# Row squares of tiles 8 to 11 on VectorE, two tiles projected earlier, and statistics of the last two tiles in common

**Profile.** How to read it: one execution, slowest core, us unless ns; L and a number is a source line. 1 busy time by engine, 2 the same in 40 slices (tenths; PEclk the granted TensorE clock), 3 DMA queues, 4 the chain that set the end, 5 groups by cost and what they waited for, 6 DMA issues and landing times.

```text
span 559.3 us, 15655 instructions; the slowest of 8 cores (553.6 to 559.3 us)
## 1 busy us (share of the span) xinstructions
PE 516.8 (92%) x5740; PEld 244.9 (44%) x5740; DVE 337.1 (60%) x723; ACT 348.2 (62%) x438; POOL 118.6 (21%) x166
## 2 busy tenths in 40 slices
PE   1989999999999989999999999999899899989973
PEld 0556644444444444433444444344344444435531
DVE  0113358553468886764677758634678854675874
ACT  0210055565555774577878767876877998897434
POOL 9400013543344232243110101010000100110020
PEclk9999999899999998999999999999999999989977
DMA  7999876538755227766510413141000510400101
GB/s 103 154 162 166 172 110 93 93 74 149 159 120 130 42 50 184 131 95 172 114 40 20 141 56 56 38 156 32 13 21 11 172 21 20 164 21 19 44 38 77
DMA packets 32055, 50.76 MB, mean 91 GB/s; under 512 B 10988, under 2 KB 13292, under 8 KB 31980
## 3 DMA queue, kind: packets, MB, share of 16 engines
q0 software_dynamic: 14976, 31.46, 32.4%
q1 hardware_dynamic: 17004, 18.29, 10.8%
HBM read 60.92 MB, written 8.52 MB: 124 GB/s over the span
## 4 chain that ended last, share of the span: by engine, by line
PE 76%; DMA 9%; ACT 5%; issue 4%; DVE 4%; POOL 2%; DVEq 0%; ACTq 0%; POOLq 0%
PE fb L1178 37%; PE ps L1285 13%; PE ob L1316 9%; PE zb L1360 5%; PE ps L1178 4%; DMA slot<-xT 4%; ACT u L1422 4%; PE zb L1316 3%; DMA wr<-wk 2%; DMA x<-x_tok 2%; PE ob L1178 2%; PE ob L1360 1%; PE fb L1248 1%; PE zb L1178 1%; DMA wr<-wq 1%
## 5 line engine op out<-in xcount | busy, mean ns | idle before, releaser
L1422 ACT ACTIVATE u<-ps 128x1024 f16<-128x1024 f32 (+2 forms) x288 | 266.0, 978 | 119.3 <-PE ps L1285 119.0
L1285 PE MATMUL ps<-qT,kT 64*128 64x256 f16 (+3 forms) x864 | 95.5, 303 | 7.8 <-ACT u L1422 7.5
L1316 PE MATMUL ob<-u,vx 128*64 128x256 f16 (+3 forms) x624 | 82.6, 321 | 0.4 <-ACT osb L1429 0.3
L1178 PE MATMUL fb<-slot,wr 128*64 128x512 f16 x512 | 71.0, 388 | 2.1 <-DVE vsum L1525 2.1
L1533 DVE SCALAR_TENSOR_TENSOR u<-u,cst_sb 128x256 f16<-128x256 f16 (+1 forms) x88 | 57.5, 662 | 22.6 <-ACT u L1422 22.1
L1098 POOL TENSOR_TENSOR osb<-osb,vsum 128x512 f32<-128x512 f32 (+1 forms) x37 | 32.2, 870 | 172.1 <-DVE osb L1544 124.6
L1178 PE MATMUL fb<-wo_sb,slot 128*64 128x512 f16 x464 | 62.4, 381 | 1.1 <-POOL slot L1106 1.1
L1178 PE MATMUL fb<-wf_sb,xqT 128*64 128x512 f16 x448 | 57.2, 380 | 0.6 <-DVE x L1704 0.6
L1285 PEld LDWEIGHTS ps<-qT,kT 64*128 64x128 f16 x864 | 26.2, 94 | 72.0 <-issue 71.3
L1178 PE MATMUL fb<-wv_sb,slot 128*64 128x512 f16 x416 | 52.7, 380 | 1.4 <-DVE x L1596 1.4
L1316 PEld LDWEIGHTS ob<-u,vx 128*64 128x64 f16 x624 | 29.3, 109 | 39.1 <-issue 27.8
(11 more groups left out here) (157 smaller groups left out, 613.3 us busy)
## 6 DMA issues: line engine op xcount, KB each, us to landing
x<-x_tok POOLq DMA_DIRECT2D x16, 512.0 KB, 4.8
out<-x SPq DMA_DIRECT2D x16, 512.0 KB, 3.1
rzb<-zscr SPq DMA_DIRECT2D x48, 128.0 KB, 3.3
slot<-xT POOLq DMA_DIRECT2D x16, 256.0 KB, 19.0
wr<-wk POOLq DMA_DIRECT2D x16, 256.0 KB, 4.6
wr<-wq POOLq DMA_DIRECT2D x16, 256.0 KB, 4.7
wk_sb<-wk POOLq DMA_DIRECT2D x8, 256.0 KB, 14.2
wv_sb<-wv POOLq DMA_DIRECT2D x8, 256.0 KB, 32.1
```

Of the source, the lines that this page charges most:

```text
L1178: m = tensor.matmul(bk[r:r + 64, :], src[:, at + r: at + r + 64], moving, start=start, stop=stop, tile_position=(0, r))
L1285: m = tensor.matmul(pt[:, ab * 512 + col: ab * 512 + col + w], kT[r:r + 64, p * T + kt * 128: p * T + (kt + 1) * 128], qT[r:r + 64, at + q ...
L1316: m = tensor.matmul(bank[r:r + 64, qo:qo + w], vx[:, at:at + 64], u[:, ab * 512 + col: ab * 512 + col + w], start=(i == 0 and j == 0), sto ...
L1422: scalar.activation(dst, src, AF.Square, bias=RSQRT2, scale=RSQRT2).then_inc(s_square, 1)
```

**Timings so far.**

- measured, median of 3: 561.34 us (558.5 to 637.4)
- the profiled execution: 560.83 us, span of its slowest core 559.3 us
- spans of the 8 cores: 553.6 to 559.3 us
- TensorE busy: 516.8 us (92%)
- ScalarE busy: 348.2 us (62%)
- VectorE busy: 337.1 us (60%)
- GpSimd busy: 118.6 us (21%)
- row squares on ScalarE (L1435): 32, mean 1062 ns, 34.0 us
- score products waiting for ScalarE, 330 to 520 us: 7.5 us, 15 times, longest 1.2 us

**Task.**

```python
# hidden_states (8, 2048, 1024); 16 heads of 64; layer norm without weights, eps 1e-5
def attn(x):
    q, k, v = proj(Wq) * 64 ** -0.5, proj(Wk), proj(Wv)      # per head
    s = einsum('bhqd,bhkd->bhqk', q, k)
    a = where(causal, 1.0 + s + 0.5 * s * s, 0.0)
    o = einsum('bhqk,bhkd->bhqd', a, v) / (sum(a, -1) + 1e-6)
    return merge_heads(o) @ Wo.T

def ffn(x):                                                  # per row of x
    x_scale = maximum(amax(abs(x)), 1e-6) / 127.0
    x_q = clip(round(x / x_scale), -128, 127)                # int8
    return (x_q @ weight_q.T) * x_scale * weight_scale + bias

x = layernorm(x + attn(x))
x = layernorm(x + ffn(x))
```

**Change tried.** The two sums of squares of tiles 8 to 11 are made on VectorE, by a multiplication of the tile with itself with an accumulator. In the list of posts, the output projections of tiles 12 and 13 stand ahead of the feed-forward of 10 and 11, and `AHEAD` goes from 6 to 10. Tiles 14 and 15 get moments and scales in common, as all other pairs (their second statistics stay apart), and their bias is added on VectorE in place, no longer by a scaled copy on ScalarE and an addition on GpSimd.

```diff
-AHEAD = 6
+AHEAD = 10
+ROWS_V = range(8, 12)
...
-            if of[0] < NT - 2:
-                put("vector", ready, 1.3, 2, ("bias",) + of)
+            put("vector", ready, 1.3, 2, ("bias",) + of)
...
     for t0 in range(0, NT, 2):
         two = (t0, t0 + 1)
-        posts += [out_proj(t, half) for t in two for half in range(2)] + [turn(t) for t in two]
+        last = [out_proj(t, half) for t in (NT - 4, NT - 3) for half in range(2)] if t0 == NT - 6 else []
+        if t0 != NT - 4:
+            posts += [out_proj(t, half) for t in two for half in range(2)]
+        posts += [turn(t) for t in two] + last
         posts += [ffn(t, half) for t in two for half in range(2)]
...
-    pairs = [(t, t + 1) for t in range(0, NT - 2, 2)] + [(NT - 2,), (NT - 1,)]
-    pair_of = {t: pr for pr in pairs for t in pr}
+    pair_of = {t: (t // 2 * 2, t // 2 * 2 + 1) for t in range(NT)}
+    pair2_of = {t: (t,) if t >= NT - 2 else pair_of[t] for t in range(NT)}
...
-            put("scalar", s[1], 1.25, 1, ("square1", t), one)
+            if t in ROWS_V:
+                put("vector", s[1], 1.4, u, ("square1_v", t), one)
+            else:
+                put("scalar", s[1], 1.25, 1, ("square1", t), one)
...
     def moments1(a, b, ready):
         u = 0 if a >= NT - 2 else 2
-        put("vector", ready, 1.75 if b - a == 2 else 1.4, u, ("moments1", a, b),
+        put("vector", ready, 1.75, u, ("moments1", a, b),
             lambda t: put("scalar", t, 0.35, 0, ("root1", a, b),
-                          lambda t: put("vector", t, 1.9 if b - a == 2 else 1.4, u, ("scales", a, b),
-                                        lambda t: [scaled(k, t) for k in range(a, b)])))
-
-    def scaled(k, t):
-        quantize(k, t)
-        if k >= NT - 2:
-            put("scalar", max(t, at.get(("stored", k - 2), t + 3.0)), 1.1, 2, ("scaled", k),
-                lambda t: put("gpsimd", t, 2.6, 0, ("bias_g", k), lambda t: at.update({("bias", k): t})))
+                          lambda t: put("vector", t, 1.9, u, ("scales", a, b),
+                                        lambda t: [quantize(k, t) for k in range(a, b)])))
...
-            put("scalar", s[1], 1.25, 1, ("square2", t), lambda r: together("m2", t, r, moments2))
+            if t in ROWS_V:
+                put("vector", s[1], 1.4, 2, ("square2_v", t), lambda r: together("m2", t, r, moments2))
+            else:
+                put("scalar", s[1], 1.25, 1, ("square2", t), lambda r: together("m2", t, r, moments2))
...
+        def rows_squared(t, out, kind):
+
+            lane.wait_ge(*((s_resid1, both("resid1", t)) if kind == 1 else (s_resid2, both("resid2", t))))
+            lane.wait_ge(s_squares_v, squares[0])
+            xt = x1[t % NX1]
+            vector.scalar_tensor_tensor(junk_v[:, :], xt[:, :], 1.0, xt[:, :], ALU.mult, ALU.mult,
+                                        accum_out=out(t, t + 1)).then_inc(s_squares_v, 1)
+            squares[0] += 1
...
-            if t >= NT - 2:
-                lane.wait_ge(s_bias_g, nth["bias_g", t])
-                yh = x1[(t - 2) % NX1][:, half * 512:(half + 1) * 512]
-            else:
-                lane.wait_ge(s_bias, nth["bias", t])
-                yh = xh
-            vector.scalar_tensor_tensor(xh, bk, 1.0, yh, ALU.mult, ALU.add,
+            lane.wait_ge(s_bias, nth["bias", t])
+            vector.scalar_tensor_tensor(xh, bk, 1.0, xh, ALU.mult, ALU.add,
                                         accum_out=(S2b if half else S2a)(t, t + 1)).then_inc(s_resid2, 1)
```

More of the change, by code:

```diff
@@ L568, in plan @@
     o.buffer, o.zsum_of = {}, {}
-    pairs = [(t, t + 1) for t in range(0, NT - 2, 2)] + [(NT - 2,), (NT - 1,)]
-    pair_of = {t: pr for pr in pairs for t in pr}
+    pair_of = {t: (t // 2 * 2, t // 2 * 2 + 1) for t in range(NT)}
+    pair2_of = {t: (t,) if t >= NT - 2 else pair_of[t] for t in range(NT)}
     seen = {}
     def together(kind, t, ready, fn):
-        pr = pair_of[t]
+        pr = (pair_of if kind == "m1" else pair2_of)[t]
         s = seen.setdefault((kind, pr), [0, 0.0])
@@ L750, in plan @@
     o.groups, o.group_of, o.tiles, o.ring_order = groups, group_of, tiles, ring_order
-    o.pair_of, o.at, o.end = pair_of, at, pe["now"]
+    o.pair_of, o.pair2_of, o.at, o.end = pair_of, pair2_of, at, pe["now"]
     return o
@@ L827, in build_nc @@
     stat = sb("stat", 16 * NT, F32)
-    junk = sb("junk", D, I8)
+    junk, junk_v = sb("junk", D, I8), sb("junk_v", D, I8)
     tri2, ident = cst[:, 0:256], cst[:, 256:384]
@@ L866, in build_nc @@
     s_spill, s_last, s_unroot = sem("spill"), sem("last"), sem("unroot")
-    s_scaled, s_final_a, s_bias_g = sem("scaled"), sem("final_a"), sem("bias_g")
+    s_final_a = sem("final_a")
     s_zconst, s_eps, s_invert, s_norm_v, s_resid1, s_highest, s_lowest, s_chain, s_moments1, s_spread1 = (
@@ L873, in build_nc @@
         sem("moments2"), sem("final"))
+    s_squares_v = sem("squares_v")
     s_add, s_norm_g = sem("add"), sem("norm_g")
@@ L922, in spill_wait, with squared_wait @@
             lane.wait_ge(s_spill_a, nth["spill_a", kk])
+    def squared_wait(lane, which, t):
+        if t in ROWS_V:
+            made = [w for w in o.vector if w[0] in ("square1_v", "square2_v")]
+            lane.wait_ge(s_squares_v, made.index((which + "_v", t)) + 1)
+        else:
+            lane.wait_ge(s_square1 if which == "square1" else s_square2, nth[which, t])
     def place_of(kk):
@@ L1112, in gpsimd_program @@
                 add(item[1])
[L1113 to L1118, removed]
             else:
@@ L1461, in scalar_program @@
                 scalar.activation(D1(a, b), D1(a, b), AF.Sqrt, bias=c_eps).then_inc(s_root2, 1)
[L1462 to L1467, removed]
             elif item[0] == "final_a":
@@ L1470, in scalar_program @@
                 xt = x1[t % NX1][:, 512 if t == NT - 1 else 0:]
-                lane.wait_ge(s_unroot, nth[("unroot", o.pair_of[t][0], o.pair_of[t][-1] + 1)])
+                lane.wait_ge(s_unroot, nth[("unroot", o.pair2_of[t][0], o.pair2_of[t][-1] + 1)])
                 scalar.activation(xt, xt, AF.Identity, bias=MSQ(t, t + 1),
@@ L1597, in resid1 @@
                                         accum_out=(S1b if half else S1a)(t, t + 1)).then_inc(s_resid1, 1)
+        squares = [0]
+        def rows_squared(t, out, kind):
[5 more added lines that the diff above has]
+            squares[0] += 1
         def highest(t):
@@ L1605, in lowest @@
             vector.tensor_reduce(MN(t, t + 1), x1[t % NX1][:, :], AX.X, ALU.min).then_inc(s_lowest, 1)
[L1607 to L1619, removed]
         def moments1(a, b):
             lane.wait_ge(s_highest, max(nth["highest", t] for t in range(a, b)))
-            if a >= NT - 2:
-                one_moments1(a)
-                return
             lane.wait_ge(s_lowest, max(nth["lowest", t] for t in range(a, b)))
@@ L1632, in moments1 @@
             linked()
-            lane.wait_ge(s_square1, max(nth["square1", t] for t in range(a, b)))
+            for t in range(a, b):
+                squared_wait(lane, "square1", t)
             vector.scalar_tensor_tensor(V1(a, b), SQ(a, b), INV1024, MSQ(a, b),
@@ L1645, in scales @@
             linked()
[L1646 to L1658, removed]
             link(vector.tensor_tensor(XS(a, b), MX(a, b), V1(a, b), ALU.mult))
@@ L1723, in moments2 @@
             linked()
-            lane.wait_ge(s_square2, max(nth["square2", t] for t in range(a, b)))
+            for t in range(a, b):
+                squared_wait(lane, "square2", t)
             vector.scalar_tensor_tensor(D1(a, b), SQ2(a, b), INV1024, MSQ(a, b),
@@ L1751, in vector_program @@
                  "highest": highest, "lowest": lowest, "moments1": moments1, "scales": scales, "quantize": quantize,
-                 "bias": bias, "resid2": resid2, "moments2": moments2, "final": final,
+                 "bias": bias, "resid2": resid2, "square1_v": lambda t: rows_squared(t, SQ, 1), "square2_v": lambda t: rows_squared(t, SQ2, 2),
+                 "moments2": moments2, "final": final,
                  "last_norm": last_norm, "unroot": unroot}
```

**Predicted.** TensorE, busy 92% of the span, was taken to bound the kernel, with its idle time to be won. Gains of 3 us in attention and 1.5 in the tail off some 561 gave 556.5, stated as 557 us, range 552.5 to 562.

**After the run.** New time over old: 1.0059, so slower.

The changed kernel is slower: 564.41 us (median of 20 runs, 561.51 to 637.96) against 561.07 us for the kernel before in the same series. The ratio is 1.0059, with a 95% interval of 1.0040 to 1.0078, so 3.3 us (0.0059 x 561), give or take 1. The runs above 575 us belong to a slower state, in which one die shows a lower granted clock, and are left out of every ratio here. The profiled execution took 562.64 us; its cores span 556.7 to 561.0 us.

A forecast was written before the change was run, and what follows sets the result against it.

The forecast's parts named there:

- 3 us of waits less 0.5 for what VectorE hands on late: Attention from about 360 us: moving squares saves TensorE's waits for ScalarE; with 0.5 for the clock, 3 us gained.
- The filler between 490 and 500 us: Late attention: feed-forward of tiles 10 and 11 fills a stretch busy 8.6 us of 10 at clock 0.83; 0.5 us gained.
- The tail: Tiles 14 and 15: tile 14 turned at 538 as before, tile 15 at once after, feed-forward ends sooner; 1.5 us gained.
- the other side: Slower case: common statistics and VectorE bias passes turn tile 14 2 us later, attention's end lacks filler; then 563 us.

The follow-up runs named there:

- the tail's part alone: The kernel before with only the common statistics of tiles 14 and 15 and their bias on VectorE; 560.38 us against 561.3, ratio 0.9990.

**Why the prediction was wrong.**

I forecast 557 us and a small gain; the kernel went from 561.07 to 564.41 us. The main cause of the loss is the squares of tiles 8 to 11 on VectorE: with them alone put back on ScalarE, the changed kernel measures 0.9986 (0.9967 to 1.0006) of the kernel before, instead of 1.0059 (1.0040 to 1.0078). That is 4.1 us, as much as was lost and a little more.

**What bounds the kernel.** I said TensorE, through the time in which it has nothing to do. This was right: its busy time stayed at 516 us of 561.

**The step that failed: "3 us of waits less 0.5 for what VectorE hands on late".** I counted the waits of TensorE that followed a square on ScalarE and took them as saved, and priced VectorE's lateness at 0.5 us. Both terms were wrong. No waits were saved in sum: the three of over 1 us near 404, 437 and 494 us went, another of 1.30 us and short ones came. From the fourth group to the end of attention the changed kernel waits 5.1 us for ScalarE (mean of 8 cores), and with the squares put back 4.8 us. With the look-ahead (`AHEAD`, how many posts are looked at) left at 6 it is 7.0 us with the squares on VectorE and 6.8 us with them on ScalarE. And the lateness was some 3 us where I had put 0.5: this part of the change was to gain 3 us, 0.5 us of it by the clock, and lost 3.1 by the traces and 4.1 by the times.

The square stands in a chain: statistics of a tile, quantization, turn, feed-forward, second statistics, store, and then the load of the tile four further on, which uses the same buffer. With the squares on VectorE tile 8 was quantized 7 us later and tile 12 13 us later, counted from the start of the fourth group. The feed-forward is TensorE's filler in attention, and 42 of its matmuls (2.6 halves of a tile's feed-forward) no longer came in time: 150 of them stood in attention, against 192 with the squares put back. Attention became 3.2 us shorter without them, but behind attention it took 5.1 us longer to the turn of tile 14, and 1.4 us more for the feed-forward of the last two tiles, of which a part ran at half clock. Together this is 3.3 us in means of the 8 cores, less 0.3 us given back at the end.

**What made it late: the work on VectorE, in either order.** With all orders held and only the eight squares moved to VectorE the kernel took 1.0048 times as long as without (1.0038 against 0.9990 of before), 3.9 us by the traces. Here the loss lies in attention itself: a mask of the scores waits behind a square, and ScalarE stands idle 1.34 us before a root whose variance comes late, with the score functions behind it; TensorE waits 1.8 us more and runs 3.4 us at half clock. With the order that `plan()` makes for squares on VectorE the loss was 3.8 us, and there it is displaced filler. That order with the squares done by ScalarE was the slowest of all, 1.0135 of before: only there did moving the squares save 3 us. So against squares on ScalarE in an order made for them, squares on VectorE lose the same with the old order and with a new one; only the form of the loss differs. The Trainium skill ("TensorE: Matmul & The Clock Gate", section "Architectural detail: the array is 16× 32×32, not 1× 128×128") says that ScalarE's and VectorE's queues are strict first in, first out. The trace agrees: the score functions that were ready stood behind the root for which ScalarE idled 1.34 us.

**The filler between 490 and 500 us.** I said that with tiles 12 and 13 projected earlier the feed-forward of 10 and 11 would fill this stretch and keep its clock. The numbers came true (busy 10.00 us of 10, clock 1.00, against 8.60 and 0.83), and by luck, for the mechanism did not: no feed-forward stood there. The output projections of tiles 12 and 13 filled it, because they ran late (108.3 to 132.2 us after the start of the fourth group, against 106.4 to 126.4 before, and 98.5 to 118.6 with the squares put back). The next ten microseconds lost what these gained: busy 7.96 us of 10, against 9.99. And the new place of tiles 12 and 13 in the list has no effect once ten posts are looked at, as the planned orders with and without it are equal.

**What I overlooked: the look-ahead.** I took the step of `AHEAD` from 6 to 10 as local to the end. It changes TensorE's order from the second group of queries on. The second and third groups take about 2 us longer (247.8 us, mean of three kernels, against 245.8, mean of five), of which about 1 us is more waits of TensorE and the rest is not traced; later 1.1 us come back. The look-ahead alone measures 1.0017 (0.9996 to 1.0039) of the kernel before. So it costs about 1 us, which the times do not tell from nothing.

**The tail.** I forecast the turn of tile 14 as before, the feed-forward of 14 and 15 closer together, and 1.5 us gained. With the tail's part alone the turn came 0.4 us sooner after attention, the feed-forward took 1.9 us less, and the last statistics 1.0 us more. With 0.4 us of attention that is 1.7 us gained by the trace from the fourth group on; by the times the ratio is 0.9990 (0.9962 to 1.0018), which doesn't tell it from nothing. The quantization of tile 14 fell from 2.18 to 0.77 us as forecast, once GpSimd added nothing beside it. The Trainium skill ("Perfetto Trace Analysis", section "Optimizing Scalar/DVE Operations") says that GpSimd and VectorE share an SBUF read port; the traces agree, since in the kernel before too tile 15's quantization, with GpSimd idle, took 0.81 us. In the whole change the turn came 2.8 us later all the same. That is close to the later turn that I gave for the other side, by another way: the displaced feed-forward of 12 and 13 brings second residuals (four behind attention, against one with the squares put back) and ScalarE's last passes of both tiles in front of the last statistics.

**The sum.** By the times the look-ahead alone is +0.9 us and the tail alone -0.6 us; of the measured +3.3 us that leaves 3.0 for the squares. Measured directly, by putting them back, they are 4.1 us, and by the traces 3.1 (195.1 against 192.0 us from the fourth group to the end). The three agree within what the times resolve, about 1 us. From the fourth group on the traces add up too: 1.1 us gained by the look-ahead and 1.7 by the tail, 3.1 lost by the squares, and 0.0 measured for the whole.

**What to carry to other kernels.**

Where the kernel's bound is an engine that lives on filler, a side engine's operation is priced by what its result releases, not by its own busy time: look up which chain it stands in and how many buffer rounds that chain has left. Moving an operation to an engine with the lower mean load (60% against 62% here) can lengthen that chain and the other engine's too, if the other waits in order for the result. And where a program makes the order, compare the orders with and without each part of the change before timing anything: one part of four had no effect beside another, and a constant meant for the end changed the order of two thirds of the kernel.

**What the runs showed of the hardware.**

TensorE's granted clock fell to half speed (1.2 of 2.4 GHz) behind waits shorter than I expected to matter, but not behind each of them. On core 0 of the changed kernel a wait of 2.16 us at 208 us was followed by half clock from 208.1 to 214.9 us, while waits of 2.15 us at 158 and 2.44 us at 186 us were followed by none. The kernel before waited 2.13 us at 211 us and had half clock from 212.1 to 215.5 us. In the changed kernel a wait of 1.30 us at about 503 us came on all cores, and the clock fell behind it on five of the eight.

In front of tile 14's turn all cores of the changed kernel wait 4.35 us. The half clock around the end of this wait lasts 6.8 us on three cores and 3.4 us on five; on core 0 the feed-forward of 14 and 15 ran at mean clock 0.76 and took 10.84 us. Behind 0.96 us of wait, with the squares put back, it ran at 1.00 on every core and took 9.00 us.

A square of 128 x 1024 float32 with accumulator takes 1.22 us on VectorE and 1.06 us on ScalarE, with 0.08 and 0.19 us for reading the accumulator.
